# Moving every second odd-block convert to ScalarE and the joins of mask bits to VectorE

## The diff under test

In even blocks of layer 0, the odd block's converts with g odd (four of eight) are no longer made by VectorE. ScalarE makes them as one Sign of 0.5 - x over 128x2048, which gives -1 (0xff) for an edge and +1 (0x01) for none, right after the signs of group g. All eight joins of the pair move from GpSimd to VectorE, as one instruction that takes bit 0x10 of `oddbits` and ors it into `mask`; the join of group g - 1 stands in group g, the last one after the block. Waits on `stage_read` are split in two counts, one for each engine that converts.

```diff
+        def by_act(u, g):
+            return u == 1 and g % 2 == 1
+
+        def wait_converted(eng, pair, u, g):
+            if by_act(u, g):
+                eng.wait_ge(stage_read_act, pair * (NG // 2) + (g // 2 + 1))
+            else:
+                eng.wait_ge(stage_read, pair * (NG + NG // 2) + (NG + g // 2 + 1 if u else g + 1))
...
# GpSimd
-                def join(pair, g):
-                    pool.wait_ge(stage_read, unit(0, pair, 1, g) + 1)
-                    pool.wait_ge(pos_ready, unit(0, pair, 0, g) + 1)
-                    pool.tensor_tensor(edges(pair, g), edges(pair, g), oddbits[:, g % 2, :], ALU.add).then_inc(edges_ready, 1)
...
-                    if layer == 0:
-                        join(0, g)
...
-                        if layer == 0 and not u and not first:
-                            join(pair, g)
...
# ScalarE
+                def odd_bits(pair, g):
+                    act.wait_ge(adj_in[g % STAGES], (2 * pair + 1) * 32 + 16 * (g // STAGES + 1))
+                    if g >= 2:
+                        act.wait_ge(edges_ready, pair * NG + (g - 1))
+                    act.activation(oddbits[:, g % 2, :].bitcast(I8), stage(g % STAGES), ACT.Sign, bias=half_one[:, :], scale=-1.0
+                                   ).then_inc(stage_read_act, 1)
...
+                        if layer == 0 and not u and by_act(1, g):
+                            odd_bits(pair, g)
+                        if first and not u:
                             continue
...
# VectorE
+                    def join(g):
+                        wait_converted(dve, pair, 1, g)
+                        dve.wait_ge(pos_ready, unit(0, pair, 0, g) + 1)
+                        dve.scalar_tensor_tensor(out=edges(pair, g), in0=oddbits[:, g % 2, :], scalar=BIT[1] * 0x01010101, in1=edges(pair, g),
+                                                 op0=ALU.bitwise_and, op1=ALU.bitwise_or).then_inc(edges_ready, 1)
...
-                        if layer == 0 and not (final and u):
+                        if layer == 0 and not u and g:
+                            join(g - 1)
+                        if layer == 0 and not (final and u) and not by_act(1 - u, g):
                             convert(pair + u, 1 - u, g)
...
+                    if layer == 0 and not u:
+                        join(NG - 1)
```

More of the change, by code:

```diff
@@ L122, in build @@
         minus_half = sb("minus_half", [P, T], F32)
+        half_one = sb("half_one", [P, 1], F32)
         offset = sb("offset", [P, BT], F32)
@@ L154, in build @@
         stage_read = sem("stage_read")
+        stage_read_act = sem("stage_read_act")
         edges_ready = sem("edges_ready")
@@ L335, in load @@
                     if not (isinstance(pair, int) and G < STAGES):
-                        sp.wait_ge(stage_read, G - STAGES + 1)
+                        if g >= STAGES:
+                            wait_converted(sp, pair, u, g - STAGES)
+                        else:
+                            wait_converted(sp, *before(pair, u), g - STAGES + NG)
                     sp.dma_start(stage(g % STAGES), adj[bass.ds(G, 1), :, :].rearrange("o p w -> (o p) w")
@@ L353, in _ @@
             pe.wait_ge(params_in, 16 * 9)
-            pe.wait_ge(cleared, 4)
+            pe.wait_ge(cleared, 5)
             for l in range(2):
@@ L474, in _ @@
             pool.memset(minus_half[:, :], -0.5).then_inc(cleared, 1)
+            pool.memset(half_one[:, :], 0.5).then_inc(cleared, 1)
             pool.memset(offset[:, :], MIX - 1.0).then_inc(offset_ready, 1)
             pool.wait_ge(offset_ready, 1)
-            pool.wait_ge(cleared, 3)
+            pool.wait_ge(cleared, 4)
             pool.affine_select(out=ident[:, :], in_=ident[:, :], compare_op=ALU.not_equal, fill=1.0,
@@ L696, in _ @@
                 act.wait_ge(vc_ready, layer + 1)
+                act.wait_ge(const_ready, 1)
                 group_signs(0, 0, 0)
@@ L798, in _ @@
             dve.wait_ge(params_in, 16 * 9)
-            dve.wait_ge(cleared, 3)
+            dve.wait_ge(cleared, 4)
             for l in range(2):
@@ L961, in bits @@
                     if layer == 0 and not u and not first:
-                        dve.wait_ge(stage_read, unit(0, pair, u, NG - 1) + 1)
+                        wait_converted(dve, pair, u, NG - 1)
                     if own and not (first and not u):
@@ L994, in bits @@
                         if layer == 0 and first and not u:
-                            dve.wait_ge(stage_read, g + 1)
+                            wait_converted(dve, pair, u, g)
                         if own:
@@ L1001, in bits @@
                         if layer == 0 and is_last(pair, u) and g >= SLOTS[0]:
-                            dve.wait_ge(stage_read, NB * NG)
+                            wait_converted(dve, pair, u, NG - 2)
+                            wait_converted(dve, pair, u, NG - 1)
                         elif not (first and not u and g < SLOTS[layer]):
```

## The program it belongs to

```python
def gat(h, mask, u, v, c, Wh, alpha):            # the same form in all three layers
    e = leaky_relu(u + v.T + c, negative_slope=alpha)
    att = softmax(where(mask, e, -inf), axis=1)
    return att @ Wh

mask = adj > 0
h = relu(layernorm(x))
x = x + gat(h, mask, ..., alpha=0.01) + bias
h = relu(layernorm(x)); outs = [h]; h0 = h
for i in range(2):
    h = 0.2 * h0 + 0.8 * elu(gat(h, mask, ..., alpha=0.2))
    outs.append(h)
return x + concatenate(outs, axis=-1) @ mlp_w + mlp_b
```

## The kernel as it stood

| | us |
|---|---|
| median of three runs (767.75 to 768.64) | 768.63 |
| span of the profiled execution | 765.9 |
| TensorE matmul busy | 627.2 (82%) |
| VectorE busy | 624.2 (81%) |
| ScalarE busy | 456.3 (60%) |
| GpSimd busy | 246.2 (32%) |
| converts on VectorE, line 773, into `oddbits` / into `mask` | 50.4 / 45.0, 32 each |
| joins on GpSimd, line 529 | 49.9, 32 of them |

### One profiled run, no edit

The page is one execution under the profiler, slowest core; times in us unless marked ns, Lnnn a source line. Parts: engine busy times, 40 slices in busy tenths (PEclk is TensorE's granted clock), DMA queues, the critical chain, the costliest instruction groups (busy, mean ns, idle before and its releaser), DMA issues.

```text
span 765.9 us, 17633 instructions
## 1 busy us (share of the span) xinstructions
PE 627.2 (82%) x6579; PEld 593.3 (77%) x6579; DVE 624.2 (81%) x1064; ACT 456.3 (60%) x807; POOL 246.2 (32%) x236
## 2 busy tenths in 40 slices
PE   3936689779688778467999999989378999999985
PEld 2826578678678667356899999988278999999975
DVE  6789999999999995499967788774699779777782
ACT  2344696777577671157657866762358866767630
POOL 2958715745555555267000000001362000000000
PEclk9997999999999999779999999999699999999998
DMA  7998689879989700000000000000000000000000
GB/s 281 202 269 237 240 320 261 309 221 359 306 184 397 180 5 11 1 28 2 1 15 3 15 14 14 15 2 15 1 28 1 9 2 9 7 7 8 8 2 14
DMA packets 27320, 76.58 MB, mean 100 GB/s; under 512 B 15008, under 2 KB 16256, under 8 KB 18944
## 3 DMA queue, kind: packets, MB, share of 16 engines
q1 hardware_dynamic: 12096, 69.46, 29.0%
q10 hardware_dynamic: 15168, 6.34, 3.7%
HBM read 74.70 MB, written 1.10 MB: 99 GB/s over the span
## 4 chain that ended last, share of the span: by engine, by line
PE 47%; DVE 20%; issue 11%; POOL 3%; DMA 3%; ACT 1%; DVEq 1%; POOLq 0%; ACTq 0%; SPq 0%
PE ps L425 43%; DVE room L1005 4%; DVE room L985 4%; DVE signs L842 3%; PE ps L392 3%; DVE yf L979 2%; DVE S L894 2%; DMA u_rows_dram<-vu 1%; DMA room<-adj_dram 1%; PE ps L379 1%; ACT signs L689 1%; DVE S L899 1%; POOL S L568 1%; POOL mask L529 1%; DVE num L914 1%
## 5 line engine op out<-in xcount | busy, mean ns | idle before, releaser
L425 PE MATMUL ps<-Y,room 128*128 128x195 bf16 x6144 | 559.9, 251 | 95.9 <-DVE room L985 66.0
L425 PEld LDWEIGHTS ps<-Y,room 128*128 128x128 fp8e4 x6144 | 533.7, 99 | 116.4 <-issue 92.2
L689 ACT ACTIVATE signs<-U,vc 128x512 int8 (+1 forms) x616 | 386.9, 709 | 63.3 <-DMA u_rows_dram<-vu 37.2
L1005 DVE SCALAR_TENSOR_TENSOR room<-mask,signs 128x512 uint32<-128x512 uint32 x192 | 151.3, 788 | 24.5 <-ACT signs L689 13.1
L985 DVE SCALAR_TENSOR_TENSOR room<-mask,room 128x512 uint32<-128x512 uint32 x192 | 144.2, 751 | 0.8
L894 DVE TENSOR_REDUCE S<-ps 128x260 f32<-128x780 f32 (+1 forms) x54 | 44.8, 871 | 69.4 <-PE ps L425 69.4
L842 DVE TENSOR_SCALAR signs<-U,nvc 128x512 uint8 (+1 forms) x152 | 89.5, 597 | 0.0
L495 POOL TENSOR_TENSOR whsum<-whsum,Wh 128x260 f32<-128x260 f32 (+1 forms) x26 | 24.4, 940 | 183.3 <-ACT Wh L642 182.3
L601 POOL TENSOR_TENSOR X<-X,yf 128x256 f32 (+2 forms) x27 | 19.8, 734 | 176.0 <-ACT yf L649 175.2
L626 ACT ACTIVATE hT<-ps 64x512 f32<-64x512 f32 (+1 forms) x27 | 14.7, 543 | 92.9 <-PE ps L379 92.9
L529 POOL TENSOR_TENSOR mask<-mask,oddbits 128x512 uint32 (+1 forms) x32 | 49.9, 1559 | 35.7 <-DVE room L985 35.7
(11 more groups left out here) (88 smaller groups left out, 322.8 us busy)
## 6 DMA issues: line engine op xcount, KB each, us to landing
room<-adj_dram SPq DMA_DIRECT2D x64, 1024.0 KB, 8.3
U<-u_rows_dram ACTq DMA_DIRECT2D x17, 256.0 KB, 4.7
U<-u_rows_dram ACTq DMA_DIRECT2D x1, 1792.0 KB, 8.9
X<-x_dram SPq DMA_DIRECT2D x4, 256.0 KB, 3.5
out_dram<-X SPq DMA_DIRECT2D x7, 128.0 KB, 1.9
u_rows_dram<-vu ACTq DMA_DIRECT2D x17, 2.0 KB, 8.1
out_dram<-X SPq DMA_DIRECT2D x2, 64.0 KB, 1.6
rhs<-w_dram SPq DMA_DIRECT2D x1, 48.0 KB, 3.7
```

The costliest lines, as they stand in the source:

```text
L425: last = pe.matmul(bank(u, i)[:, k * PARTS * E1:(k + 1) * PARTS * E1], weights(s, which, jj, i), yhat(j, k), start=(j == 0 and k == 0), st ...
L689: last = act.activation(s8[:, jj * BW:(jj + 1) * BW], urow(pair, u), ACT.Sign, bias=vc[:, j:j + 1])
L1005: dve.scalar_tensor_tensor(out=slot(s, 0), in0=edges(pair, g), scalar=bit, in1=signs[:, g % TSLOTS, :], op0=ALU.bitwise_and, op1=ALU.bitwi ...
```

## Expected

VectorE was taken to pace layer 0 at 60.3 us a pair, falling to about 53, or 55 with ScalarE as rival. 5 us gained over four pairs, the first uncertain, made 18 us: 751 us, within 741 to 762.

## Timing with the edit

Slower: a run takes 0.98% more time than it did.

The median of four runs is 775.63 us (772.73 to 778.17) against 768.2 us before (767.75 to 768.64, with a fourth run beside the three known at the prediction): the ratio is 1.0098, with a 95% interval of 1.0072 to 1.0124. The change makes the kernel slower by about 1%. The profiled execution took 775.78 us, with a span of 774.0 us.

The account below looks back on a forecast made before the run.

Parts of the forecast that it names:

- The step that failed: Layer 0: ScalarE's even-block work, 30 us against VectorE's 27, and its converts' join waits make a pair 55 us, not 53.
- The sum for ScalarE: Even block of layer 0: 20 us of signs, 9 us of converts and 1.5 us of copies, 30 us.
- One convert on ScalarE: Even blocks of layer 0: a 2048-wide Sign on ScalarE should take about 2.2 us.
- the relief from moving the joins: VectorE in layer 0: GpSimd joins lengthen neighbouring instructions about 1.07 us for seven of eight, 7.5 us a pair.
- The converts' own gain: Layer 0: four odd-block converts leave VectorE, 1.13 us each, 4.5 us a pair, against 4.8 us for eight added joins.
- The sentence on the other side: Even blocks: ScalarE converts near 3 us wait behind late loads, signs queue, blocks reach 33 us; about 773 us; slower 0.09.

## Looking back

### Why the prediction was wrong

The forecast was 751 us, 18 us faster; measured were 775.63 us, 7.4 us slower.

**The main cause.** ScalarE's new converts, which wait, stand in its queue ahead of the copies that TensorE needs to go on. Between 100 and 290 us TensorE waited 31.6 us for those copies after the change and 0.3 us before, while its waits for VectorE's masks fell from 33.1 to 4.2 us: what VectorE's relief gave, ScalarE's queue took back. With the same converts placed behind the copies the kernel took 761.87 us instead of 775.63; with only the second of an even block's four converts (group 3) placed behind, 760.59 us. That one waits for a join on VectorE, and this join stands behind a reduction that waits for TensorE's previous block: ScalarE, TensorE and VectorE wait for each other in turn, once in each even block from the second on.

That the time even rose lies in the matmuls. TensorE was idle for 69.5 us of layer 0 before and 68.6 us after, but its matmuls were busy 216.3 us instead of 208.8, at a mean granted clock of 0.90 instead of 0.96. The idle time came in longer pieces, up to 6.1 us between 100 and 290 us where the longest had been 2.6, and right after a wait of 5.90 us the clock stood at 0.50. That the longer waits brought the clock down is read from this order; no run changed the clock alone.

The Trainium skill ("PSUM — Partial Sum Buffer", section "Engine vs sequencer instructions") says that the queues of ScalarE and VectorE are strict FIFO. The trace agrees: the copy of `hT` at 183.51 us, whose rows TensorE had turned by 177.2, began 1.91 us after the convert ahead of it, which had waited 3.60 us for a load.

**The step that failed.** The prediction summed ScalarE's work in an even block (30 us against 27 on VectorE), noted that the converts wait for joins two groups back, and priced both together at 2 us a pair: 55 us instead of 53. It weighed ScalarE as a stock of work, against VectorE's. What counted was its position between two steps of TensorE. Pairs took 62.5 and 68.3 us, not 55. An idle Sign of the same size in the same place in the last three even blocks of the kernel before, waiting for nothing, left the time at 768.12 us (ratio 0.9999, 0.9987 to 1.0012), so the 30 us of work had room in the pairs of about 60 us; in a pair of 55 us that was not measured.

**What was left out.** The sum for ScalarE had no waits in it, though it waited 26.9 us for the stores of the u rows in layer 0 before the change (121 to 302 us). It had 27.4 us of waiting for turned rows besides; in the run with idle Signs that wait shrank (from 21.6 to 9.6 us between 100 and 290 us) and the time stayed. Such slack does not help against a convert that waits for a load or a join and then holds up the copies.

**What was right.** One convert on ScalarE was put at about 2.2 us and took 2.00. The Trainium skill ("ScalarE: Activation LUTs", section "What ACT_TABLE_LOAD costs") gives 280 ns + 0.833 ns a column for an instruction whose bias is an operand of one value per partition, by which an estimate for 2048 columns is 1.99 us; the trace agrees. The joins on GpSimd did slow VectorE: with the joins alone moved to VectorE and all converts left there, the kernel took 761.75 us (ratio 0.9927, 0.9911 to 0.9944), and the stretch up to the second pair, the first block among it, gained 3.3 us where the prediction took this as uncertain.

**What was mis-sized.** Each join on GpSimd lengthens the VectorE instruction beside it, and the relief from moving the joins was put at 7.5 us a pair, 1.07 us for seven of eight. The trace of before has about 6.5: 1.07 us for five, about 0.5 for two, nothing for the reduction that reads PSUM. Against 4.8 us for the joins on VectorE the net is 1.7 by the rows and 1.1 to 1.4 as measured, not 2.7. The Trainium skill ("SBUF — State Buffer", section "Who interferes with whom") says that VectorE and GpSimd lock a shared pair of ports for a whole instruction, and that an instruction of VectorE with at most one SBUF input, outside its 2-port modes, does not contend. The trace agrees on both: in the kernel before, the convert begun at 185.13 ended at 187.42, 1.1 us after the join had, as did those at 202.65, 210.13 and 214.63 after theirs, and the reduction from PSUM took 1.83 us with a join beside it or without. So what a convert loses depends on how long the join has already run when it begins (0.57 us at 202.65, where the join was 1.03 us ahead). The product at 207.54, which began 0.07 us after its join, lost only about 0.5 us; the rows do not say why.

**The converts' own gain.** Taking 4.5 us a pair from VectorE was to pay for the joins there. In the medians it never showed: the kernel with converts on ScalarE behind the copies (761.87 us) is no faster than the one with the joins alone moved (761.75 us). Their profiled executions (758.21 and 761.15 us) show what became of it: in layer 0 TensorE was idle for 54.4 us in the former and 62.8 in the latter, but its matmuls were busy 213.3 us against 208.1, at a mean clock of 0.91 against 0.96. So the converts did free time, most of which went into slower matmuls; and TensorE still waits 19.9 us for ScalarE's copies. Whether a better place for all four would keep the gain was not tried.

**The sentence on the other side** had late loads holding up converts and signs queueing behind them, at 773 us. Its size was near, its mechanism a part: the loads were late (7.1 us), but the larger part came from the convert that waits for a join, and what queued to harm was the copies, not the signs.

### What to carry to other kernels

When work moves to an engine that is idle two fifths of the time, ask first what stands behind it in that engine's queue and what the new instruction waits for, and only then how long it takes: 23.9 us of work that waits for nothing cost nothing here beside a VectorE that set the pace, and converts of the same length that wait cost 13.8 us by their place ahead of two copies. A new wait on another engine is dangerous where that engine's releasing instruction itself stands behind a wait on the engine you feed: follow the loop by hand. Put what other engines are waiting for ahead of what may wait. And compare TensorE's idle and busy time as sums before and after: here its idle time stayed, and the loss stood in matmuls at a lower clock.

### What the runs showed of the hardware

TensorE's granted clock was lower after the new, longer waits. These are windows of the kernel after (us, busy time and instructions of TensorE, weight loads, VectorE, ScalarE, GpSimd; granted clock; DMA share; GB/s):

```profile
177.80:180.60 2.80, 2.80 (x32) 2.60 (x31) 2.80 (x4) 0.20 (x1) 2.10 (x2) 1.00 1.02 427
185.45:189.70 4.25, 4.25 (x33) 3.79 (x32) 0.69 (x1) 3.53 (x6) 0.00 (x0) 0.66 0.99 403
195.65:198.40 2.75, 2.75 (x18) 2.52 (x19) 1.54 (x3) 2.75 (x6) 1.49 (x1) 0.50 1.01 420
```

Before the 3.50 us wait the clock is at 1.00; after it, a group of 32 matmuls takes 4.29 us instead of 2.90 at a mean of 0.66 (0.50 up to about 188.4 us, then 1.00); after the next wait, of 5.90 us, the clock is at 0.50, which is the 1.2 GHz level. In the third pair it averages 0.88 (180.5 to 248.8 us), against 1.00 in the same pair before, where TensorE's longest wait between 100 and 290 us is 2.6 us. Over the whole span the mean clock is 0.937 against 0.957, and the matmuls of the attention (line 440) were busy 566.9 us against 559.9. In layer 0 the lengthening (208.8 to 216.3 us of all matmuls) is as large as the loss there, as TensorE's idle time did not grow; no run took the clock apart from the waits.
